# First global attention: three chunks of values and one sum with ones in the four column tiles of one bank, maxima two blocks at a time

### What is the reference?

```python
B, N, D = x.shape
scale = HD ** (-0.5)                      # H = 8, HD = 32
qkv = x @ w_qkv.T
q, k, v = jnp.split(qkv, 3, axis=-1)
...
sim = jnp.einsum('bhid,bhjd->bhij', q, k) * scale
attn = jax.nn.softmax(sim, axis=-1)
o = jnp.einsum('bhij,bhjd->bhid', attn, v)
```

### Which lines change?

In the first global attention a quad now holds three chunks of values and, in its fourth tile, the product of ones with one sum of those same three exponentials; both land in one bank, and the bank of the denominators is gone. There are eight quads in a step, issued in pairs after slots 11, 17, 23 and 30, the last with a narrow round for the 25th chunk. GpSimd makes the first seven sums of a step, two additions each, the second on the result of the first. VectorE makes the eighth: two additions at slot 25, and at slot 27 a third that puts the 64 rows of the last chunk onto it. The maxima go by two blocks per item, in two buffers of two banks. One store per step carries values and denominators, one copy on ScalarE instead of two; three sides instead of four are added up per head. `PACE`, which places the projections among the items, goes from 8 to 4.

```diff
-    PACE = 8
-    SUMS = 8
+    PACE = 4
+    VALUE_SIDES, DEN_SIDES = (SIDES - 1, 1) if APART else (SIDES, SIDES)
+    ROUNDS = (NCH - 1) // VALUE_SIDES
+    SUMS = ROUNDS
+    POOL_ADDS, DVE_ADDS = (VALUE_SIDES - 1) * (SUMS - 1), VALUE_SIDES
+    SHORT = N - P * (NCH - 1)
-    M_BUFS, GB = (3, 1) if APART else (2, 2)
+    M_BUFS, GB = 2, 2
...
+    END = NCH - 1 + (LAG + 2 if APART else LAG)
+    if APART:
+        burst_at = [2 * VALUE_SIDES * (b + 1) + LAG + 1 for b in range(ROUNDS // 2 - 1)] + [END]
+        value_rounds = [at(burst_at[r // 2]) for r in range(ROUNDS)]
+        first_sums, short_sums = at(NCH), at(NCH + 2)
...
             for g in range(STEPS):
-                for i in range(PAIRS):
...
+                for t in range(SUMS - 1):
+                    n = NCH * g + VALUE_SIDES * t
+                    for i in range(1, VALUE_SIDES):
+                        pool.wait_ge(exp_done, n + i + 1)
+                        if i > 1:
+                            pool.wait_ge(paired, POOL_ADDS * g + (VALUE_SIDES - 1) * t + i - 1)
+                        elif g >= 1:
+                            pool.wait_ge(weighed, NCH * (g - 1) + VALUE_SIDES * (t + 1))
+                        one = prob[:, n % PROBS, :] if i == 1 else sums[:, t, :]
+                        pool.tensor_tensor(sums[:, t, :], one, prob[:, (n + i) % PROBS, :], ALU.add).then_inc(paired, 1)
...
             def weigh(g, r):
-                pe.wait_ge(exp_done, NCH * g + SIDES * (r + 1))
+                pe.wait_ge(exp_done, NCH * g + VALUE_SIDES * (r + 1))
+                if APART and r < ROUNDS - 1:
+                    pe.wait_ge(paired, POOL_ADDS * g + (VALUE_SIDES - 1) * (r + 1))
+                elif APART:
+                    pe.wait_ge(short_summed, DVE_ADDS * (g + 1))
                 if r == 0 and g >= 1:
                     pe.wait_ge(o_copied, g)
-                for i in range(SIDES):
-                    c = SIDES * r + i
+                for i in range(VALUE_SIDES):
+                    c = VALUE_SIDES * r + i
                     mm = pe.matmul(psO[COL * i:COL * (i + 1), 0:TB], values(g, c), prob[:, (NCH * g + c) % PROBS, :],
                                    start=(r == 0), stop=False, skip_group_check=True)
+                if APART:
+                    mm = pe.matmul(psO[COL * VALUE_SIDES:P, 0:TB], ones[:], sums[:, r, :],
+                                   start=(r == 0), stop=(r == ROUNDS - 1), skip_group_check=True)
...
+            def first_sum(g):
+                n, own = NCH * g + VALUE_SIDES * (SUMS - 1), sums[:, SUMS - 1, :]
+                dve.wait_ge(exp_done, n + VALUE_SIDES)
+                if g >= 1:
+                    dve.wait_ge(weighed, NCH * (g - 1) + VALUE_SIDES * SUMS)
+                dve.tensor_tensor(own, prob[:, n % PROBS, :], prob[:, (n + 1) % PROBS, :], ALU.add).then_inc(short_summed, 1)
+                dve.wait_ge(short_summed, DVE_ADDS * g + 1)
+                dve.tensor_tensor(own, own, prob[:, (n + 2) % PROBS, :], ALU.add).then_inc(short_summed, 1)
+            def short_sum(g):
+                own = sums[0:SHORT, SUMS - 1, :]
+                dve.wait_ge(exp_done, NCH * (g + 1))
+                dve.wait_ge(short_summed, DVE_ADDS * g + 2)
+                dve.tensor_tensor(own, own, prob[0:SHORT, (NCH * g + NCH - 1) % PROBS, :], ALU.add).then_inc(short_summed, 1)
...
                 for m in items_at(n) if n < SLOTS else ():
                     item(m)
+                for g in first_sums.get(n, ()):
+                    first_sum(g)
+                for g in short_sums.get(n, ()):
+                    short_sum(g)
```

More of the change, by code:

```diff
@@ L1133, with attention @@
 SIDES = P // COL
-def attention(nc, core, name, hd, qk, steps, V, part, part_den, den_rec, normed):
+def attention(nc, core, name, hd, qk, steps, V, part, den_rec, normed):
     APART = values_width(hd) == hd
@@ L1152, in attention @@
     RING, PROBS, LAG = 3, 16, 4
-    PACE = 8
-    SUMS = 8
+    PACE = 4
     O_RING = 2
-    ROUNDS, PAIRS = NCH // SIDES, NCH // 2
-    DENS = PAIRS // SIDES
-    M_BUFS, GB = (3, 1) if APART else (2, 2)
+    VALUE_SIDES, DEN_SIDES = (SIDES - 1, 1) if APART else (SIDES, SIDES)
[4 more added lines that the diff above has]
+    M_BUFS, GB = 2, 2
     PIECE = hd * NQ // P
@@ L1229, in at @@
         return out
[L1232 to L1239, removed]
+    END = NCH - 1 + (LAG + 2 if APART else LAG)
[3 more added lines that the diff above has]
+        first_sums, short_sums = at(NCH), at(NCH + 2)
+    else:
+        value_rounds = [at(SIDES * r + SIDES - 1 + LAG) for r in range(ROUNDS - 1)] + [at(END)]
+        first_sums, short_sums = {}, {}
+    step_ends, copies, stores = at(END), at(END), at(END + 1)
+    AFTER = NCH * steps + END + 1 - NCH
     T_LOAD, T_DEN, T_REC, T_ADD, T_REC_BACK, T_DIVIDE, T_NORMED = (AFTER + x for x in (1, 20, 21, 22, 33, 46, 47))
@@ L1260, in attention @@
         laid_out = [sem(f"laid_out{i}") for i in range(2)]
-        s_ready, exp_done, weighed, paired, den_summed, o_copied, d_copied = map(
-            sem, ("s_ready", "exp_done", "weighed", "paired", "den_summed", "o_copied", "d_copied"))
+        s_ready, exp_done, weighed, paired, short_summed, o_copied = map(
+            sem, ("s_ready", "exp_done", "weighed", "paired", "short_summed", "o_copied"))
         row_loaded = [sem(f"row_loaded{i}") for i in range(2)]
@@ L1272, in attention @@
         O = sb("O", [P, O_RING, TB])
-        sides, whole = sb("sides", [P, SIDES, PIECE]), sb("whole", [P, PIECE])
+        sides, whole = sb("sides", [P, VALUE_SIDES, PIECE]), sb("whole", [P, PIECE])
         rec = sides[:, 0, :]
-        den = sb("den", [DP, SIDES, NQ // DP])
+        den = sb("den", [DP, DEN_SIDES, NQ // DP])
         if APART:
-            sums, D = sb("sums", [P, SUMS, TB]), sb("D", [P, O_RING, TB])
-            ones, tail_ones = sb("ones", [P, COL]), sb("tail_ones", [P, COL])
-            psD = pb("psD", [P, 512])
+            sums, ones = sb("sums", [P, SUMS, TB]), sb("ones", [P, COL])
+        OUT_ROWS = COL * VALUE_SIDES + 1 if APART else P
         psS, psM, psO = pb("psS", [P, RING, 512]), pb("psM", [P, M_BUFS * GB, 512]), pb("psO", [P, 512])
@@ L1284, in attention @@
         if APART:
-            clears += [(ones[:], 1.0), (tail_ones[:], 0.0), (tail_ones[0:N - P * (NCH - 1), :], 1.0)]
-        STORES = 2 if APART else 1
+            clears += [(ones[:], 1.0)]
         def row_wait(eng, k):
@@ L1335, in store @@
                 sp.wait_ge(o_copied, g + 1)
[L1336 to L1341, removed]
+                sp.dma_start(part[u, 0:OUT_ROWS, TB * s:TB * (s + 1)], O[0:OUT_ROWS, g % O_RING, :]).then_inc(o_stored[g % O_RING], 16)
             def stored_through(g):
@@ L1352, in load_back @@
                     sp.wait_ge(divided, u)
-                sp.dma_start(sides[:], bass.AP(part.tensor, u * P * NQ, [[PIECE, P], [COL * NQ, SIDES], [1, PIECE]])
+                sp.dma_start(sides[:], bass.AP(part.tensor, u * P * NQ, [[PIECE, P], [COL * NQ, VALUE_SIDES], [1, PIECE]])
                              ).then_inc(back, 16)
-                first, step = (u * SIDES * NQ, NQ) if APART else ((u * P + hd) * NQ, COL * NQ)
-                sp.dma_start(den[:], bass.AP((part_den if APART else part).tensor, first,
-                                             [[NQ // DP, DP], [step, SIDES], [1, NQ // DP]])).then_inc(den_back, 16)
+                den_row = u * P + (COL * VALUE_SIDES if APART else hd)
+                sp.dma_start(den[:], bass.AP(part.tensor, den_row * NQ, [[NQ // DP, DP], [COL * NQ, DEN_SIDES], [1, NQ // DP]])
+                             ).then_inc(den_back, 16)
             def store_rec(u):
-                sp.wait_ge(rec_done, SIDES * (u + 1))
+                sp.wait_ge(rec_done, DEN_SIDES * (u + 1))
                 sp.dma_start(den_rec[u].rearrange("(p n) -> p n", p=DP), den[:, 0, :]).then_inc(rec_stored, 16)
@@ L1364, in load_rec @@
                 sp.wait_ge(rec_stored, 16 * (u + 1))
-                sp.wait_ge(combined, (SIDES - 1) * (u + 1))
+                sp.wait_ge(combined, (VALUE_SIDES - 1) * (u + 1))
                 sp.dma_start(rec, bass.AP(den_rec.tensor, u * NQ, [[0, hd], [PIECE, P // hd], [1, PIECE]])
@@ L1372, in store_normed @@
                              ).then_inc(normed_stored, 16)
-            PER_STORE = 16 * (1 + SIDES) if APART else 16
+            PER_STORE = 16
             for n in range(-1, LAST_SLOT):
@@ L1435, in weigh @@
                     mm = pe.matmul(psO[COL * i:COL * (i + 1), 0:TB], values(g, c), prob[:, (NCH * g + c) % PROBS, :],
                                    start=(r == 0), stop=False, skip_group_check=True)
[L1437 to L1448, removed]
@@ L1450, in last_chunk @@
-            def last_chunk(g, ps, w):
-                c, wd = NCH - 1, TB // SIDES
+                if APART:
+                    mm = pe.matmul(psO[COL * VALUE_SIDES:P, 0:TB], ones[:], sums[:, r, :],
```

(39 more changed lines are left out.)

### What did one profiled run look like?

One profiled execution on the slowest core, in us unless ns is written; L12 is line 12 of the kernel. 1 busy time (PEld: TensorE's weight loads), 2 busy tenths in 40 slices (PEclk: granted clock), 3 DMA queues, 4 the chain that ended last, 5 costly groups with the idle time before them and its releaser, 6 DMA issues. The chain is left out here.

```text
span 2486.4 us, 46385 instructions; the slowest of 8 cores (2463.5 to 2486.4 us)
## 1 busy us (share of the span) xinstructions
PE 2162.7 (87%) x16081; PEld 1329.6 (53%) x16081; DVE 1613.9 (65%) x3959; ACT 1371.4 (55%) x3070; POOL 871.2 (35%) x801
## 2 busy tenths in 40 slices
PE   3599999737999999999999999999486996899984
PEld 1477777434555555555555555555255554555542
DVE  3588878455777777777777777775234453777842
ACT  4288888412566666666666666666123452365661
POOL 1121211001566667666667667677100002000000
PEclk9799999756899999999999999999675996799995
DMA  4322322022112212021221212010303001121111
GB/s 128 87 43 44 52 44 47 3 50 58 22 39 54 50 40 68 9 79 26 59 49 46 58 39 65 13 55 14 97 6 70 1 1 19 13 31 28 28 23 26
DMA packets 100835, 104.46 MB, mean 42 GB/s; under 512 B 71128, under 2 KB 89274, under 8 KB 97314
## 3 DMA queue, kind: packets, MB, share of 16 engines
q1 hardware_dynamic: 100602, 101.49, 18.2%
HBM read 44.58 MB, written 26.63 MB: 29 GB/s over the span
## 5 line engine op out<-in xcount | busy, mean ns | idle before, releaser
L1540 DVE TENSOR_REDUCE a_part_max<-a_psM 128x1 f32<-128x448 f32 (+1 forms) x1600 | 988.7, 673 | 338.1 <-PE a_psM L1406 336.3
L1513 ACT ACTIVATE a_prob<-a_psS 128x448 f32<-128x448 f32 (+1 forms) x1800 | 821.3, 541 | 414.4 <-PE a_psS L1420 411.2
L1313 POOL TENSOR_TENSOR a_sums<-a_prob 128x448 f32<-128x448 f32 x672 | 769.3, 1164 | 367.1 <-ACT a_prob L1513 366.8
L1420 PE MATMUL a_psS<-a_QS,a_KS 97*128 97x448 f32 (+1 forms) x1800 | 683.2, 395 | 7.5 <-ACT a_prob L1513 3.9
L1406 PE MATMUL a_psM<-a_KS,a_QS 96*128 96x448 f32 (+1 forms) x1792 | 655.7, 388 | 23.6 <-DVE a_part_max L1540 9.3
L1420 PEld LDWEIGHTS a_psS<-a_QS,a_KS 97*128 97x128 f32 x1800 | 337.8, 191 | 293.5 <-ACT a_prob L1513 150.8
L1435 PE MATMUL a_psO<-a_prob,a_V 128*32 128x448 f32 (+1 forms) x3456 | 409.2, 545 | 0.0
L1406 PEld LDWEIGHTS a_psM<-a_KS,a_QS 96*128 96x128 f32 (+1 forms) x1792 | 342.8, 193 | 93.6 <-DVE a_part_max L1540 46.9
L512 ACT ACTIVATE na_S<-na_S,na_low 112x280 f32<-112x280 f32 x448 | 223.8, 524 | 65.0 <-DVE na_low L544 62.6
L446 PE MATMUL na_psT<-ident,na_S 112*100 112x112 f32 (+1 forms) x1344 | 202.9, 263 | 16.7 <-ACT na_probT L500 12.8
L435 PE MATMUL na_psS<-na_KS,na_QS 128*112 128x280 f32 x448 | 170.7, 383 | 25.5 <-DMA na_KS<-scratch_na_qk 22.1
(11 more groups left out here) (275 smaller groups left out, 1745.5 us busy)
## 6 DMA issues: line engine op xcount, KB each, us to landing
scratch_a_part<-a_O SPq DMA_DIRECT2D x56, 224.0 KB
a_sides<-scratch_a_part SPq DMA_DIRECT2D x8, 1568.0 KB, 7.4
scratch_na_qk<-np_parts SPq DMA_DIRECT2D x14, 448.0 KB, 2.7
na_QS<-scratch_na_qk SPq DMA_DIRECT2D x64, 98.0 KB
na_KS<-scratch_na_qk SPq DMA_DIRECT2D x64, 98.0 KB
a_KS<-a_k_hi SPq DMA_DIRECT2D x16, 392.0 KB
a_QS<-a_q_hi SPq DMA_DIRECT2D x16, 392.0 KB
scratch_a_den<-a_D SPq DMA_DIRECT2D x224, 1.8 KB
```

The lines of the kernel that those rows point to most:

```text
L1313: pool.tensor_tensor(sums[:, k % SUMS, :], prob[:, n % PROBS, :], prob[:, (n + 1) % PROBS, :], ALU.add).then_inc(paired, 1)
L1420: pe.matmul(psS[:, n % RING, 0:TB], KS[u % 2][r, P * c:P * (c + 1)], QS[u % 2][r, TB * s:TB * (s + 1)], start=True, stop=True).then_inc(s_ ...
L1513: act.activation(prob[:, n % PROBS, :], psS[:, n % RING, 0:TB], ACT.Exp, scale=scale).then_inc(exp_done, 1)
L1540: dve.tensor_reduce(part_max[0:QC, seg[0] % 2, at:at + len(pairs)], psM[0:QC, bank:bank + len(pairs), 0:KB], AX.X, ALU.max).then_inc(item_ ...
```

### How fast was the old version?

| | before |
|---|---|
| median of three runs | 2478.87 us (2473.74 to 2485.88) |
| profiled execution | 2488.18 us, span 2486.4 us |
| TensorE matmul busy, whole span | 2162.7 us (87%) |
| VectorE busy, whole span | 1613.9 us (65%) |
| ScalarE busy, whole span | 1371.4 us (55%) |
| GpSimd busy, whole span | 871.2 us (35%) |
| 1200 to 1320 us, inside the stage: TensorE | 118.92 of 120 us, granted clock 1.00 |
| 1200 to 1320 us: VectorE | 90.11 us |
| 1200 to 1320 us: ScalarE | 75.34 us |
| 1200 to 1320 us: GpSimd | 83.95 us |

### What was predicted before the run?

TensorE was taken to bound the stage: a 19.8 us step, 1.3 us saved against a stall of 1.7 to 2.9 us, likeliest 20.3 us, 28 us longer in all. Predicted 2507 us, range 2425 to 2570 us.

### What happened to the run time?

New time over old: 1.0805, so slower.

The changed kernel took 2679.07 us (2674.03 to 2682.83, median of four), against 2482.38 us for the kernel before in the same comparison: 1.0805 times as long, 95% interval 1.0772 to 1.0838. It is slower by about 200 us, in the direction of the forecast but far outside its range of 2425 to 2570 us. The medians count every run, and the ratios leave out disturbed ones, as one of the kernel before that took 2621.45 us.

What follows compares the result with a forecast made beforehand.

Steps and rivals of the forecast that it cites:

- The stall itself: TensorE waits for VectorE between the quads after slot 23 and those after slot 30: 1.7 to 2.9 us in each step.
- The additions: VectorE's three dependent additions of 448 columns before the last quads: 0.6 to 1.0 us each, 1.8 to 3.0 us together.
- TensorE's own speed after the stall: TensorE's seven slots after slot 23 were put at about 3.2 us; the sum had no term for a lower clock.
- The saving on TensorE: One quad of nine, narrow rounds and two of six turns fall away: 1.3 us of a step, 73 us over 56 steps.
- 14 additions fit into a step: GpSimd's additions at 1.17 us each take 16.4 us of a step, so they fit if dependence adds little.
- The way to the other side: VectorE without backlog, additions of 0.5 us overlapping the reductions' wait: about 2430 us; faster by over 0.5% had chance 0.28.

### Why was the prediction right in its direction and wrong in its size?

The main cause of the measured outcome: VectorE makes the eighth sum of each step in three additions (3.05 us of a step) between reductions for which TensorE waits, and TensorE then stands still for 1.9 to 2.8 us in nearly every step and behind that, in most of them, runs for a while at half clock. With only the three additions and TensorE's wait for them left out (the eighth product with ones then reads one chunk, so part of the denominators is missing, and TensorE's work is the same), the kernel took 2472 us instead of 2679 us, 0.9969 of the kernel before. The stage of the first global attention grew by 193 us: 127 us more idle time of TensorE, 108 us lost to the lower clock, and 42 us of work saved.

- **The stall itself.** Forecast: one reduction, two additions, one reduction and the third addition hold TensorE for 1.7 to 2.9 us between the quads after slot 23 and those after slot 30. This held. Idle stretches of 1.95 us (at the buffer of maxima) and 2.75 us (at the sum) were measured, and the idle time grew by 127 us, 2.3 us in each of the 56 steps. The forecast step of 20.3 us held 1.8 us of it (18.5 us without a stall, plus 1.8), the low end. The steps that ran wholly at full clock took 20.7 to 21.5 us, but for one, against 19.5 us of a typical step before.
- **The additions.** Forecast at 0.6 to 1.0 us each, from additions of 784 columns; measured 0.95, 1.45 and 0.65 us, in sum 3.05 us, just over the top of the forecast. An addition alone took 0.62 us, and one that met an addition of GpSimd 1.45 us. The additions of 784 columns from which they were forecast, 1.39 us on average where one depends on another, took from 0.96 to 1.81 us each, which dependence alone does not explain.
- **The step that failed: TensorE's own speed after the stall was taken as unchanged.** The sum had a term for the idle time and none for the clock. In the stage the granted clock fell from 1.00 to 0.91, which is 108 us of the 193 us that the stage grew, 1.9 us of a step; its level went from 2.4 to 1.2 GHz behind idle stretches of about 2 us, just as the last two quads of the step were due. Without this term the kernel would have taken an estimated 2679 - 108 = 2571 us, at the upper end of the forecast range. Steps with the same wait of 1.9 us took 20.7 to 21.5 us where the clock stayed full and 22.3 to 24.1 us where it fell. When TensorE was given 440 useless products (about 90 us of work) where it would have been idle, the clock rose to 0.97 and the kernel became 64 us faster. That shows the low clock to be an effect of the idle time, and a cost beside it.
- **The saving on TensorE.** Forecast 1.3 us of a step: a quad of 0.8 us, 0.1 us of narrow rounds, 0.4 us of turns between scores and quads. The size held, but only with maxima by one block. With that part put back (one block per item, in four buffers, and the projections placed as before), TensorE's work at full clock was 1033 us in the stage against 1101 us before: 68 us, 1.2 us of a step. A turn cost 0.34 us in both: four slots and a quad took 2.74 us before (1309.62 to 1312.36), and six slots and two quads 4.31 us (1201.30 to 1205.61), beyond 0.206 us for each product of the slots and 0.75 us for each quad. The two-block items, to which the forecast gave no cost on TensorE, took back about 0.5 us of a step: with them, and the additions left out, the work at full clock was 1063 us, 38 us or 0.7 us of a step less than before, and six slots and two quads took 4.50 us (1305.70 to 1310.20), with two short waits for ScalarE among the scores that the one-block kernel does not have.
- **GpSimd.** Forecast: 14 additions fit into a step. They do; it still stood idle for 139 of 500 us, and with VectorE's additions gone its 14 dependent additions allowed steps of 18.7 us.
- **The way to the other side** (a stall under 0.5 us and 2430 us) did not come about, and even without any addition on VectorE the kernel took 2472 us. With the two-block items the change had about 10 us to win, by which the stage was then shorter: of the 38 us of saved work, 15 us more idle time and 13 us more of half clock took most, chiefly by a wait that the forecast did not have. The row of maxima now arrives too late in some steps: 20 us of waiting in the stage where the additions are left out, up to 3.5 us at a time, and the clock fell behind each of the six long ones; before, it was 0.7 us. No run has both, one-block maxima and no additions on VectorE. The transfers of a head's results are issued two slots earlier in a step, and in the timeline of the changed kernel the row's transfers went out right behind one of them (from 1313.82 us, with 408 GB/s in the two microseconds from 1316) although the row was ready at 1311.2 us. That this order is the cause was read from the trace and not tested.

### What carries over to other kernels?

Where an engine paces the kernel, work put on a helper engine is priced by where it stands in that engine's order: three additions, 3 us together, between reductions that TensorE waits for cost it some 2 us of idle time in each step, though VectorE was busy for only about 70% of the stage. A forecast stall of TensorE must be priced twice, once as idle time and once for the clock behind it; here they were 127 and 108 us. Whether the low clock costs beside the idle time can be asked directly, by filling the idle time with useless work: here the kernel got 64 us faster and the clock rose from 0.91 to 0.97. And a larger item, chosen to save instructions on one engine, can cost the engine that feeds it: the two-block items took about 0.5 us of TensorE's time in each step.

### What did the runs show of the hardware?

- The granted clock fell from 1.00 to 0.50 behind idle stretches of TensorE of 1.9 to 2.8 us, but not behind every one: after 1.80 us of idle time that ended at 1348.3 us, and after several of 1.93 to 1.95 us, it stayed at 1.00, and the quads' passes took 0.55 us. With one-block maxima it also fell in many steps behind a stretch of 1.5 us, mostly with a second of 0.8 us near it. With the useless products put in, it fell behind none of the 17 waits for the sum, of up to 1.2 us each.
- VectorE's addition of 448 columns took 0.61 us at its shortest and 1.45 us beside GpSimd's additions, and GpSimd's own, 1.14 us as a rule, took up to 2.48 us beside them. The reductions from the accumulation banks were not touched: 1.083 us with the additions and 1.083 us without.
- The same GpSimd addition waiting for its own predecessor cost little: 1.145 us of median against 1.146 us for the independent one, and 1.28 us from start to start (1306.12 to 1307.40) against 1.11 us (1307.40 to 1308.51).
